# Block-triangular inverses of the delta rule: full 128x128 products against 64x64 tiles with the new columns alone, gate logits from the latent's product, and another order of the engines' work

## The diff under test

The products of levels 1 and 2 are made by 64x64 tiles on the two diagonal quarters of each matrix, and only with the columns that the level fills: the upper blocks of V and Z, the lower of X, 32 moving columns a tile. Level 3 is a 64x64 product on one tile with 64 columns. V, ZV and VX of a tile lie side by side in one bank, the two tiles of a chunk in two banks, and at level 3 all lies in one. VectorE masks and adds the two tiles by an instruction each, on 64 partitions and 128 elements, and clears the other half of V by a memset at levels 1 and 2. The gate's weights follow the latent's in memory, and one product of 38 columns gives both the latent and the logits; the gate's own matmuls and their semaphore go. The wait for both chunks' inverses moves from `seq_u` to `seq_p`. `ORDER` is other for all engines. The mask `lowT` holds -1 in the blocks that a level fills and 0 elsewhere.

```diff
@@ -40,69 +40,69 @@
...
     "PE": (
...
-         "ddddbdmfdmfddmdddbdfbdbdbdmdddffmdbddfdmfbmdbmddfbdmfddfdbdfdddmdddbddddfbbdbddbdmdbddmdbdbdmbmbmaeabamadmaabm"
...
+         "dbmffdbdbmdbdbmddfdffddbmdfdfddbbdbdmdbfddmdfdfdbdddmdbbdbdmbddmddmddfmdfdbdmdddembdbddbdbmddbdmdmdbdmbbbbbamb"
...
@@ -119,8 +119,7 @@
...
         w += [(f"wof{l}", 4 * D), (f"w1{l}", 2 * HID), (f"w2{l}", 3 * D), (f"cols{l}", 9)]
-    w += [("Wq", D), ("Wqr", D), ("Wdkv", LAT), ("Wuk", D), ("Wukr", D), ("Wuv", D), ("Wo", D), ("latcols", 2)]
-    w += [("gate", NE)]
+    w += [("Wq", D), ("Wqr", D), ("Wdkv", LAT), ("gate", NE), ("Wuk", D), ("Wukr", D), ("Wuv", D), ("Wo", D), ("latcols", 2)]
     w += [(f"e{n}{i}", D) for i in range(NE + 1) for n in ("u", "w", "d")]
@@ -251,17 +250,17 @@
 def steps_moe(b):
...
     if b == LAST:
-        s = [("lat", b), ("mq", b, 0, 0), ("rope", b, 0, 0), ("mq", b, 0, 1), ("rope", b, 0, 1), ("lat_apply", b), ("split", b, 0, 0), ("left", b, 0, 0),
+        s = [("lat", b), ("mq", b, 0, 0), ("rope", b, 0, 0), ("mq", b, 0, 1), ("rope", b, 0, 1), ("lat_apply", b), ("gate", b), ("split", b, 0, 0), ("left", b, 0, 0),
              ("latT", b), ("mq", b, 1, 0), ("mq", b, 1, 1), ("split", b, 0, 1), ("left", b, 0, 1), ("send", b, 0), ("rope", b, 1, 0), ("rope", b, 1, 1),
              ("split", b, 1, 0), ("left", b, 1, 0), ("mv", b), ("split", b, 1, 1), ("left", b, 1, 1), ("send", b, 1),
-             ("gate", b), ("gate_exp", b), ("gate_pick", b)]
+             ("gate_exp", b), ("gate_pick", b)]
         for e in range(NE + 1):
...
     s = [("mq", b, 0, 0), ("rope", b, 0, 0), ("mq", b, 0, 1), ("rope", b, 0, 1), ("split", b, 0, 0), ("left", b, 0, 0), ("lat", b),
-         ("split", b, 0, 1), ("left", b, 0, 1), ("send", b, 0), ("lat_apply", b), ("latT", b),
+         ("split", b, 0, 1), ("left", b, 0, 1), ("send", b, 0), ("lat_apply", b), ("gate", b), ("latT", b),
          ("mq", b, 1, 0), ("rope", b, 1, 0), ("mq", b, 1, 1), ("rope", b, 1, 1), ("split", b, 1, 0), ("left", b, 1, 0), ("mv", b),
-         ("split", b, 1, 1), ("left", b, 1, 1), ("send", b, 1), ("gate", b), ("gate_exp", b), ("gate_pick", b)]
+         ("split", b, 1, 1), ("left", b, 1, 1), ("send", b, 1), ("gate_exp", b), ("gate_pick", b)]
     return s + [(n, b, e) for e in range(NE) for n in ("eu", "ew", "e_down")] + [("eu", b, NE), ("ew", b, NE)]
@@ -401,12 +400,12 @@
...
             "k": lambda c: 3, "beta": lambda: 3, "kT": lambda c: 3, "G": lambda c: 3, "bg": lambda: 0,
-            "qT": lambda h: h % 2, "V": lambda k, c: c % 2, "VX": lambda k, c: c % 2, "ZV": lambda k, c: 2,
+            "qT": lambda h: h % 2, "V": lambda k, c, r=0: ((0, 0), (0, 1), (0, 1), (1, 1))[k][r] if c % 2 == 0 else ((2, 2), (2, 0), (2, 0), (2, 2))[k][r],
             "B": lambda c: 0, "P": lambda c: 1, "U": lambda c: 2, "O": lambda c: 1, "dS": lambda c: 2, "o": lambda: 1, "oT0": lambda: 1,
...
             "mS": lambda b, t: (4, 0)[t % 2] if b == LAST else 0, "mrow": lambda: 0, "mST": lambda b, n: (1, 5)[n % 2] if b == LAST else 1, "mPV": lambda: 2, "matg": lambda: 2, "aT": lambda: 2, "fin": lambda: 2,
-            "gate": lambda b: 7 if b == LAST else 3, "eu": lambda b: 3, "ew": lambda b: 6 if b == LAST else 3, "ey": lambda b: 7 if b == LAST else 3,
+            "eu": lambda b: 3, "ew": lambda b: 6 if b == LAST else 3, "ey": lambda b: 7 if b == LAST else 3,
             "hT": lambda: 4, "fq": lambda c: (4, 5, 4, 5)[c], "fk": lambda c: (5, 4, 5, 4)[c], "fv": lambda c: (4, 5, 4, 5)[c],
@@ -414,6 +413,10 @@
...
         def place(name, *i):
             return bank[BANKS[name](*i)]
+
+        def latent_tiles(b):
+
+            return v3(place("lat", b)[:, 0:NT * (LAT + NE)], NT)
@@ -644,6 +646,23 @@
         def shifts(n):
...
             return 16 * (2 * (n // 2 + 1) - (n % 2) * ((n + 1) // NT))
+
+        def tile(ap, r):
+
+            return ap[64 * r:64 * r + 64, :, 64 * r:64 * r + 64]
+
+        def half(ap, k, upper):
+
+            return ap.rearrange("p h (m two b) -> p h m two b", two=2, b=BLK << (k - 1))[:, :, :, int(upper)]
+
+        def product(name, k, c, r):
+
+            at = ("V", "ZV", "VX").index(name) * P
+            return place("V", k, c, r)[64 * r:64 * r + 64, at:at + P].rearrange("p (h m b) -> p h m b", h=H0, b=BLK << (k - 1))
+
+        def last_product(name, c):
+            at = ("V", "ZV").index(name) * 2 * P
+            return v3(place("V", LEVELS - 1, c)[0:64, at:at + 2 * P], H0)
         def at_level(k, c, levels, first=0):
@@ -884,45 +903,53 @@
                 def inv_v(b, k, c):
...
                     Lc, Xc, Zc = v4(L, 2, H0)[:, c % 2], v4(X, 2, H0)[:, c % 2], v4(Z, NT, H0)[:, c]
-                    ps = place("V", k, c)
                     if k == 0:
...
                         elif c == 1:
-                            pe.wait_ge(qT_copied, H0 * (b + 1))
+                            if b > 1:
+                                pe.wait_ge(fin_done, b - 1)
                         elif c == 2:
...
                         else:
-                            pe.wait_ge(o_copied, NT * b + 2)
-                        m = transposes(ps, lambda i: Xc[:, i])
+                            pe.wait_ge(S_done, (NT - 1) * b + 2)
+                        m = transposes(place("V", k, c), lambda i: Xc[:, i])
                     else:
...
                             pe.wait_ge(L_loaded[c % 2], 16 * (2 * b + c // 2 + 1))
+                            if c == 0:
+                                pe.wait_ge(qT_copied, H0 * (b + 1))
+                            elif c == 2:
+                                pe.wait_ge(o_copied, NT * b + 2)
                         else:
...
                         for h in range(H0):
-                            m = mm(ps[:, h * P:(h + 1) * P], Lc[:, h], Zc[:, h], start=True, stop=True)
+                            if k == LEVELS - 1:
+                                m = mm(last_product("V", c)[:, h], Lc[64:P, h, 0:64], Zc[64:P, h, 64:P], start=True, stop=True)
+                                continue
+                            for r in range(2):
+                                m = mm(product("V", k, c, r)[:, h], tile(Lc, r)[:, h], half(tile(Zc, r), k, True)[:, h],
+                                       start=True, stop=True, skip_group_check=True)
                     m.then_inc(V_psum, 1)
...
                 def inv_zx(b, k, c):
-                    n = NT * LEVELS * b + at_level(k, c, LEVELS)
                     Xc, Vc = v4(X, 2, H0)[:, c % 2], v4(Vm, 2, H0)[:, c % 2]
-                    pe.wait_ge(Z_done, n)
-                    if k == 1 and c == 2:
-                        pe.wait_ge(S_done, (NT - 1) * b + 2)
-                    if k == 1 and c == 0 and b > 1:
-                        pe.wait_ge(fin_done, b - 1)
                     pe.wait_ge(Vm_done, NT * (LEVELS - 1) * b + at_level(k, c, LEVELS - 1, 1) + 1)
-                    ps = place("ZV", k, c)
                     for h in range(H0):
-                        m = mm(ps[:, h * P:(h + 1) * P], Xc[:, h], Vc[:, h], start=True, stop=True)
+                        if k == LEVELS - 1:
+                            m = mm(last_product("ZV", c)[:, h], Xc[0:64, h, 0:64], Vc[0:64, h, 64:P], start=True, stop=True)
+                            continue
+                        for r in range(2):
+                            m = mm(product("ZV", k, c, r)[:, h], tile(Xc, r)[:, h], half(tile(Vc, r), k, True)[:, h],
+                                   start=True, stop=True, skip_group_check=True)
                     m.then_inc(ZV_psum, 1)
                     if k < LEVELS - 1:
-                        ps = place("VX", k, c)
                         for h in range(H0):
-                            m = mm(ps[:, h * P:(h + 1) * P], Vc[:, h], Xc[:, h], start=True, stop=True)
+                            for r in range(2):
+                                m = mm(product("VX", k, c, r)[:, h], tile(Vc, r)[:, h], half(tile(Xc, r), k, False)[:, h],
+                                       start=True, stop=True, skip_group_check=True)
                         m.then_inc(VX_psum, 1)
...
                 def seq_b(b, c):
@@ -937,6 +964,8 @@
                 def seq_p(b, c):
...
                         pe.wait_ge(o_copied, NT * b + c)
+                    if c % 2 == 0:
+                        pe.wait_ge(Z_done, NT * LEVELS * b + LEVELS * (c + 2))
                     ps = place("P", c)
@@ -947,8 +976,6 @@
...
                 def seq_u(b, c):
-                    if c % 2 == 0:
-                        pe.wait_ge(Z_done, NT * LEVELS * b + LEVELS * (c + 2))
                     pe.wait_ge(R_done, NT * b + c + 1)
@@ -1097,11 +1124,12 @@
...
                     for c in range(NT):
-                        m = mm(place("lat", b)[:, c * LAT:(c + 1) * LAT], xn2T[:, c * P:(c + 1) * P], W("Wdkv"), start=True, stop=True)
+                        m = mm(latent_tiles(b)[:, c], xn2T[:, c * P:(c + 1) * P], w_sb[:, W_AT["Wdkv"][0]:W_AT["gate"][0] + NE], start=True, stop=True)
```

(135 more changed lines are left out.)

## The computation

```python
# x: (8, 512, 128), heads H = 4, DK = 128, DV = 32
q, k, v, beta = x @ Wq, x @ Wk, x @ Wv, sigmoid(x @ Wb)      # k is normalised
def step(S, inp):
    q_t, k_t, v_t, b_t = inp
    pred = einsum('bhk,bhkv->bhv', k_t, S)
    S = S + k_t[..., :, None] * ((v_t - pred) * b_t[..., None])[..., None, :]
    return S, einsum('bhk,bhkv->bhv', q_t, S)
...
# second layer, x normalised again: 128 features, latent 32, 6 experts, 2 of them picked
lat = layernorm(x @ W_dkv) * ln_gamma + ln_beta              # keys and values come from lat
logits = x @ gate_w.T + gate_b
probs = sigmoid(logits); w, idx = top_k(probs, 2)
y = sum over experts of ge[:, e] * (silu(x @ ew1[e].T) * (x @ ew3[e].T)) @ ew2[e].T
```

## Where the time went without the edit

| | before |
|---|---|
| median of 3 runs | 2113.69 us (2106.97 to 2117.87) |
| profiled execution, its own time / its span | 2117.65 us / 2115.9 us |
| TensorE (PE) busy, share of the span | 1873.9 us, 89% |
| VectorE (DVE) busy | 1379.2 us, 65% |
| ScalarE (ACT) busy | 929.5 us, 44% |
| GpSimd (POOL) busy | 814.6 us, 38% |
| chain that ended last | PE 70%, DVE 12%, ACT 7%, issue 6%, POOL 2%, DMA 1% |
| granted TensorE clock, mean | 0.948 |

### Profiler output for the unedited kernel

One profiled execution on the slowest core, in us unless ns is written; L12 is line 12 of the kernel. 1 busy time (PEld: TensorE's weight loads), 2 busy tenths in 40 slices (PEclk: granted clock), 3 DMA queues, 4 the chain that ended last, 5 costly groups with the idle time before them and its releaser, 6 DMA issues.

```text
span 2115.9 us, 40870 instructions
## 1 busy us (share of the span) xinstructions
PE 1873.9 (89%) x15168; PEld 1256.3 (59%) x15168; DVE 1379.2 (65%) x3346; ACT 929.5 (44%) x2449; POOL 814.6 (38%) x819
## 2 busy tenths in 40 slices
PE   2697679999999989999899999999899999988787
PEld 1484438655684557746585557846586557845443
DVE  3454547677658776677677776687676776576373
ACT  1233433356334743357433654346423663346323
POOL 2334534265233643246232652355242641344000
PEclk9798889999989999999999999999999999999887
DMA  4200112101211012200121012210221012120020
GB/s 169 66 24 6 37 37 59 47 17 31 59 38 47 20 36 64 72 17 24 46 59 47 20 36 63 56 28 14 60 59 47 19 29 60 33 57 9 6 76 7
DMA packets 126613, 89.72 MB, mean 42 GB/s; under 512 B 42168, under 2 KB 113976, under 8 KB 126136
## 3 DMA queue, kind: packets, MB, share of 16 engines
q1 hardware_dynamic: 126128, 86.44, 15.1%
q10 hardware_dynamic: 288, 0.67, 0.1%
HBM read 46.84 MB, written 25.17 MB: 34 GB/s over the span
## 4 chain that ended last, share of the span: by engine, by line
PE 70%; DVE 12%; ACT 7%; issue 6%; POOL 2%; DMA 1%; SPq 0%; ACTq 0%; DVEq 0%; POOLq 0%
PE bank L669 8%; PE bank L920 4%; PE bank L699 4%; PE bank L906 4%; PE bank L1049 3%; PE bank L776 3%; DVE nmx L1589 3%; PE bank L925 3%; PE bank L1035 2%; PE bank L756 2%; PE bank L786 2%; ACT soft L1214 2%; PE bank L705 2%; PE bank L815 2%; PE bank L1007 2%
## 5 line engine op out<-in xcount | busy, mean ns | idle before, releaser
L1781 POOL TENSOR_TENSOR soft<-soft,prec 128x512 f32<-128x512 f32 x128 | 132.8, 1040 | 476.9 <-DVE prec L1435 476.4
L1300 ACT ACTIVATE shared<-bank 128x512 f32<-128x512 f32 (+1 forms) x384 | 200.8, 528 | 252.8 <-PE bank L1035 251.4
L1589 DVE TENSOR_REDUCE nmx<-bank 128x1 f32<-128x512 f32 (+3 forms) x352 | 222.0, 635 | 87.1 <-PE bank L1007 84.3
L1214 ACT ACTIVATE soft<-bank,nmax 128x128 f32<-128x128 f32 x512 | 179.7, 380 | 155.0 <-DVE nmax L1427 155.0
L1742 POOL TENSOR_TENSOR qk_rs<-qk_rs,minus_half 128x16 f32<-128x16 f32 x64 | 187.6, 2931 | 5.3
L1758 POOL TENSOR_TENSOR q_f<-q_f,rot 128x256 f32<-128x256 f32 x64 | 49.4, 771 | 304.0 <-DVE rot L1417 304.0
L1035 PE MATMUL bank<-shared 75*128 75x384 bf16 (+3 forms) x512 | 147.3, 316 | 0.0
L1034 PE MATMUL bank<-b_sb 128*128 128x128 bf16 x512 | 117.5, 230 | 29.0 <-ACT shared L1300 27.1
L699 PE MATMUL bank<-w_sb,hT 128*128 128x512 f32 x256 | 137.7, 623 | 3.0 <-DVE rot L1417 2.9
L1007 PE MATMUL bank<-shared 72*128 72x256 bf16 (+3 forms) x512 | 127.1, 300 | 0.0
L669 PE MATMUL bank<-c_sb,soft 128*128 128x128 f32 x608 | 97.7, 290 | 32.7 <-DVE soft L1369 16.4
(11 more groups left out here) (242 smaller groups left out, 4737.6 us busy)
## 6 DMA issues: line engine op xcount, KB each, us to landing
shared<-parts_dram SPq DMA_DIRECT2D x64, 288.0 KB
vm<-v_f SPq DMA_DIRECT2D x112, 128.0 KB, 2.4
parts_dram<-parts SPq DMA_DIRECT2D x96, 128.0 KB, 2.4
L_dram<-the SPq DMA_DIRECT2D x32, 256.0 KB, 2.3
shared<-X_dram SPq DMA_DIRECT2D x32, 256.0 KB, 3.2
shared<-L_dram SPq DMA_DIRECT2D x32, 256.0 KB, 3.9
w_sb<-weights SPq DMA_DIRECT2D x1, 4167.0 KB, 19.3
x_tm<-x SPq DMA_DIRECT2D x8, 256.0 KB, 4.2
```

The lines of the kernel that those rows point to most:

```text
L1214: a = af(v4(p_sb, 2, 4)[:, j, g], place("fS", j)[:, g * P:(g + 1) * P], ACT.Exp, bias=nmax[:, at:at + 1], accum_out=psums[:, at:at + 1])
L1300: af(v4(PTm, 2, GROUP)[:, u % 2, i, 0:n], place("mST", b, i)[:, 0:n], ACT.Exp).then_inc(mexp_done, 1)
L1589: reduce(v3(nmx[:], HM)[:, h:h + len(heads), c], v3(place("mS", b, t)[:, 0:len(heads) * (c + 1) * P], len(heads)), AX, ALU.max, negate=Tru ...
L1781: tt(p, p, spread(prec[:, at:at + NPAIR], P), ALU.mult).then_inc(fnorm_done, 1)
```

## Measured

New time over old: 0.9602, so faster.

The changed kernel takes 2026.35 us (median of 4 runs, 2022.87 to 2032.26) against 2110.33 us (2105.34 to 2117.87) before: ratio 0.9602, 95% interval 0.9562 to 0.9642. The profiled execution took 2022.87 us, its span is 2021.0 us.

What follows compares the result with a forecast made beforehand. The prediction took TensorE to set the pace: 106 us saved in the inverses' products and 7 from the gate, about 113, of which four fifths, 90 us, come through, giving about 2024 us, between 1970 and 2080.

Steps and rivals of the forecast that it cites:

- That TensorE sets the pace: From 360 to 800 us TensorE is busy 411.67 of 440 us, VectorE 309.85; time taken off TensorE moves everything behind forward.
- The products' saving: TensorE's 256 inverse products fill 228 us; 192 new ones take about 100 us, 64 of level 3 22, saving 106.
- The row of 0.35 us for 8 instructions: Level 3 of the inverses: 64 products of 8 instructions, priced by eight narrow ones that took 0.35 us, make 22 us.
- The gate's size: The gate's own product on TensorE goes, 0.84 us eight times, another 7 us; the wider latent product keeps its weight loads.
- That four fifths come through: Of TensorE's 113 us, 90 reach the end; gaps from other streams' waits remain and shorter matmuls expose VectorE's part.
- VectorE: its sizes: In the inverses two adds of 284 ns replace one of 686 ns, the memset takes that back; VectorE is not the limit.
- The clock as the way to a slower kernel: Over the whole span an emptier TensorE lowers the clock from 0.97 to 0.90: 137 us more, near 2161; slower has 0.05.

## Afterwards

### Why the time came out as predicted, and which steps missed

The forecast was 2024 us, the time 2026.35. Two sizes missed in opposite directions, and one condition was not seen. That TensorE's time in the inverses is what the change takes off was right; that the sum came within 3 us is luck. The forecast let 85 us through from the products and 6 from the gate; by the runs the products gave 62 to 78 and the gate 21.

**The main cause.** The kernel became 84 us faster since TensorE, which sets the pace, has less to do in the inverses and, under the new orders, is busy there nearly without a gap in seven of the eight sequences and at full clock in six. With the full 128x128 products put back under the new orders the kernel took 2099.54 us, 0.9894 of before, against 0.9602 for the whole change. So the 64x64 tiles are worth 2.9 to 3% under these orders, some 62 us by the ratios (73 between the medians; the kernel before took 2110.33 us beside one and 2121.58 beside the other). In the profiles the stretches in which the inverses of a sequence lie, from their first product to their last, add up to 518.5 us with full products and 440.8 with tiles, 77.7 less. The gate's product, removed alone from the kernel before, gave 0.9892, 21 us. The new orders and the gate together, without the tiles, gave nothing beyond that.

**That TensorE sets the pace: held, under the new orders.** With every product of the inverses computed twice, the changed kernel took 2141.71 us, 115 us more (102 by the ratios to before). The stretches in which the inverses lie grew by 114.9 us. In a middle sequence of the changed kernel TensorE is busy 53.8 of 53.9 us there. The forecast had TensorE give up about 113 us in all; its busy time fell by 104.7.

**The products' saving: overstated, by the last level.** The forecast took the new product of 16 instructions at 0.52 us or less and the last level's, of 8, at 0.35, and a saving of 13.3 us for each sequence (106 in all). The first measured 0.47 to 0.58 us, over the bound wherever it stands behind other work. The last level measured 0.53 to 0.60, about as much as 16 instructions: its 8 all stand on one tile and cost 67 to 75 ns each on average, while 16 that alternate between two tiles cost 29 to 36. The row of 0.35 us for 8 instructions came from products on 32-column tiles side by side and did not apply. Eight such products a sequence cost 1.4 to 2 us more than forecast, and the measured saving is 11.4 us for a sequence in the middle of the eight (65.3 us for the stretch with full products in the same order, 53.9 with the tiles). Over all eight it is 77.7 us, mainly since the clock fell in the first two sequences of the changed kernel (to means of 0.83 and 0.94) and not with full products; the first saved 0.3 us.

**The gate's size: understated threefold.** The forecast gave 7 us, eight times the product's 0.84. The removal alone gave 21. In the kernel before the granted clock fell to 0.50 at or right behind that product in four of seven sequences, and the matmuls after it took twice as long (2.06 us against 1.06 for the same group); without the product the clock stayed at 1.00 in all seven. In one such sequence 0.84 us were the product and 3.27 the clock. The profile before showed this: the stretch had a mean clock of 0.95 with TensorE busy all the time. The forecast read it off only as a mean of 0.97 over 440 us.

**That four fifths come through: right in size, by an argument that left out its condition.** The forecast spoke of gaps and of VectorE's part of each level, let a fifth go for them, and had no term for the new orders. With the tiles under the old orders the kernel took 2129.05 us, 1.0036 of before, and with the gate's logits from the latent's product as well 2114.07 us, 0.9982: nothing of the tiles' saving came through. There the second product of a level (ZV) follows the first (V) so closely that TensorE waits 0.2 to 0.5 us for VectorE's mask between them at four places, and up to 1.5 us ahead of other steps, 5 us in a sequence, nearly all of it for VectorE; and the clock falls to a mean of 0.84 to 0.94 over the stretch, which takes 3 to 10 us more. Together they eat most or all of the 11 us (an estimate) that the tiles save in a sequence. Under the new orders transposes of another stream stand between the V of one chunk and the next, VectorE takes the first mask as soon as V is there, and in a middle sequence 53.8 of 53.9 us are busy at a clock of 1.00. So tiles and orders gain together: the tiles gain nothing under the old orders, and the new orders gain nothing beyond the gate with full products.

**VectorE: its sizes held, and that it is not the limit held under the new orders alone.** The forecast set two instructions of 284 ns for one of 686, with a memset beside. They measured 266 to 286 ns and 272, and the groups of masks and adds went from 175.0 us to 150.4. With the tiles under the old orders all but 0.2 us of the 5 that TensorE waits in a sequence are waits for VectorE.

**The clock as the way to a slower kernel: real, but not in this form.** The forecast saw an emptier TensorE at a lower clock and 2161 us. The changed kernel's mean clock is 0.941 against 0.948. Under the old orders, with the tiles alone, it came to pass in part: 2129 us at 0.914, 0.4% slower than before.

What stays open: which condition lets the clock fall. With the products doubled under the old orders it fell to a mean of 0.76 in one sequence and stayed at 1.00 in another, with the same work and gaps of 1.4 us in both. In the second sequence of the changed kernel it fell to 0.50 for a time although TensorE was busy 56.83 of 56.91 us. Why the gate's product brings the fall is therefore not shown, only that it goes away with the product. Which engine's order matters most was not tried.

### What to carry to other kernels

When the products of a dependent chain are shortened, make the orders anew so that other work stands between them and covers the step that they wait for, and price both together: here the tiles alone lost 0.4%, the orders with full products gained nothing beyond the gate, and under the new orders the tiles gained 3%. Look at the granted clock in stretches of a few microseconds around a small product before its worth is set at its own duration. A neighbour's duration carries over to a new product only with its arrangement on the array: as many tiles, used in the same turn.

### What the runs showed of the hardware

A product of 0.84 us with 6 columns cost 4.1 us, since the clock fell from 1.00 to 0.50 behind it while TensorE was busy without a gap, and came back after some 7 us. In two other sequences it stayed down as long, in a fourth for some 14 us. In the kernel with the tiles alone and every product twice it stayed low for some 40 us in a sequence, in stretches without a gap as well:

```profile
1340.00:1344.00 4.00, 4.00 (x37) 2.72 (x36) 2.12 (x7) 0.60 (x1) 0.00 (x0) 0.50 0.00 0
1356.00:1360.00 4.00, 4.00 (x55) 3.40 (x54) 1.14 (x4) 0.00 (x0) 0.00 (x0) 0.50 0.00 0
1364.00:1368.00 4.00, 4.00 (x12) 2.15 (x12) 0.42 (x1) 1.20 (x2) 0.00 (x0) 0.50 0.65 191
```

TensorE is busy 4.00 of 4 us in each, at 0.50.

Sixteen f32 instructions of 64x64 that alternate between two tiles took 0.47 us and eight on one tile 0.53 to 0.60. The starts in the trace say why: the two tiles' instructions start 7 ns apart and the next pair 58 ns later, and those on one tile also start 58 ns apart. So the step of a tile is the same with 32 columns as with 64, and it is the second tile that halves the cost. Behind a matmul of another shape the sixteen took 0.58 us, 0.11 more, and the work behind them pays too: eight transposes took 1.02 us behind such a product and 0.87 behind full-size ones. The Trainium skill, on the page "TensorEngine Tiling (Array Packing)" under "Key Properties", says that different tiles load weights and multiply in parallel and that a change of the tiling mode drains TensorE; the pairs that start 7 ns apart agree with the first and the 0.11 us fit the second.
